# Prologue of an attention kernel: order of key, query and value products, of two loads, and of constant fills

**Trace summary.** The page is one execution under the profiler, slowest core; times in us unless marked ns, Lnnn a source line. Parts: engine busy times, 40 slices in busy tenths (PEclk is TensorE's granted clock), DMA queues, the critical chain, the costliest instruction groups (busy, mean ns, idle before and its releaser), DMA issues.

```text
span 619.5 us, 11796 instructions
## 1 busy us (share of the span) xinstructions
PE 541.5 (87%) x4378; PEld 315.6 (51%) x4378; DVE 449.4 (73%) x1000; ACT 312.9 (51%) x638; POOL 207.9 (34%) x232
## 2 busy tenths in 40 slices
PE   3768999999998956999797999999999999999462
PEld 1425566677666753778753344353535353345341
DVE  4787778778873676556676788888888888635756
ACT  1445677776777713444154454645555555542032
POOL 1300000000000422423301747667676767782100
PEclk9789999999999976999998999999999999999865
DMA  5432513644658334017120001010100000000000
GB/s 141 98 88 46 132 55 77 194 121 76 198 160 178 124 105 111 1 52 167 51 63 1 1 13 51 13 52 13 51 13 2 13 3 11 2 1 1 0 0 16
DMA packets 40480, 38.62 MB, mean 62 GB/s; under 512 B 16768, under 2 KB 32488, under 8 KB 40424
## 3 DMA queue, kind: packets, MB, share of 16 engines
q1 hardware_dynamic: 40424, 37.87, 23.4%
HBM read 26.42 MB, written 0.23 MB: 43 GB/s over the span
## 4 chain that ended last, share of the span: by engine, by line
PE 75%; DVE 15%; ACT 4%; issue 4%; POOL 1%; DVEq 0%; ACTq 0%; POOLq 0%
PE bank L1415 13%; PE bank L1348 10%; PE bank L1337 6%; PE bank L1385 6%; PE bank L1403 6%; PE bank L1387 5%; DVE mxc L716 5%; PE bank L1380 5%; PE bank L1554 5%; PE bank L1572 4%; PE bank L1330 3%; PE bank L1616 2%; PE bank L1652 2%; ACT P L1170 2%; PE bank L1310 1%
## 5 line engine op out<-in xcount | busy, mean ns | idle before, releaser
L716 DVE TENSOR_REDUCE mxc<-bank 128x1 f32<-128x500 f32 x336 | 213.9, 668 | 70.3 <-PE bank L1348 67.4
L1170 ACT ACTIVATE P<-bank 125x448 f32<-125x448 f32 x240 | 122.5, 546 | 60.4 <-PE bank L1387 38.4
L394 POOL TENSOR_TENSOR partial<-w,partial 125x448 f32<-125x448 f32 x72 | 83.7, 1188 | 11.1 <-ACT w L1170 8.4
L612 POOL TENSOR_TENSOR MB<-mx,mmask 128x224 bf16<-128x224 f32 x16 | 9.6, 600 | 218.2 <-DVE mx L722 187.0
L1385 PE MATMUL bank<-QS,KS 128*128 128x448 bf16 x192 | 69.0, 359 | 0.9 <-ACT QB L1151 0.9
L1380 PE MATMUL bank<-QS,KS 128*128 128x224 bf16 x384 | 66.1, 263 | 3.2 <-ACT P L1170 1.4
L1387 PE MATMUL bank<-QB,KS 128*128 128x448 bf16 x192 | 68.5, 357 | 0.0
L1170 ACT ACTIVATE w<-bank 125x448 f32<-125x448 f32 x96 | 49.5, 545 | 33.3 <-PE bank L1387 32.2
L1348 PE MATMUL bank<-KS,QS 128*128 128x500 bf16 x168 | 62.4, 378 | 4.1 <-DVE mxc L716 4.0
L394 POOL TENSOR_TENSOR partial<-P,partial 125x448 f32<-125x448 f32 x40 | 49.9, 1257 | 6.1 <-ACT P L1170 5.2
L1380 PEld LDWEIGHTS bank<-QS,KS 128*128 128x128 bf16 x384 | 32.6, 99 | 27.6 <-ACT P L1170 8.8
(11 more groups left out here) (211 smaller groups left out, 905.5 us busy)
## 6 DMA issues: line engine op xcount, KB each, us to landing
xT<-in_ctxT SPq DMA_DIRECT2D x16, 750.0 KB, 4.4
KS<-halves SPq DMA_DIRECT2D x48, 93.8 KB, 2.6
KS<-partial SPq DMA_DIRECT2D x32, 93.8 KB, 2.3
ctxN<-in_ctx SPq DMA_DIRECT2D x4, 750.0 KB
QS<-in_ctx SPq DMA_DIRECT2D x4, 750.0 KB
w<-in_L_ffn_w SPq DMA_DIRECT2D x2, 1024.0 KB
KS<-O SPq DMA_DIRECT2D x16, 93.8 KB, 2.2
KS<-KS SPq DMA_DIRECT2D x8, 187.5 KB, 2.5
```

The costliest lines, as they stand in the source:

```text
L394: unit.tensor_tensor(SP[:, half, :], a, other, ALU.add).then_inc(A[f"sum{half}"], 1)
L716: nc.vector.tensor_reduce(mxc[:, rt * NCH + j:rt * NCH + j + 1], bank[(c + par) % 2][:, 0:CH], AX.X, ALU.max)\
L1170: nc.scalar.activation(probabilities(L, k), score_bank[k % RING_S][0:KT, 0:HALF], ACT.Exp, scale=scale)\
```

**Timings so far.**

| what | value |
|---|---|
| median of 3 runs | 622.16 us |
| profiled execution: time, span | 621.27 us, 619.5 us |
| busy share over the span: PE, DVE, ACT, POOL | 87%, 73%, 51%, 34% |
| mean granted TensorE clock over the span | 0.945 |
| granted clock 14-20 / 20-24 / 24-30 / 30-40 us | 1.00 / 0.85 / 0.53 / 1.00 |
| busy of 6 us in 24-30 us: PE, DVE | 5.80, 3.41 us |
| busy of 6 us in 30-36 us: PE, DVE | 4.98, 5.21 us |
| first score tile (L1380) starts at | 42.48 us |
| issue of the context load of batch 0 | 6.99 us |
| median time from issue to landing of a context load, first 46 us | 5.0 us |

**Reference program.**

```
z = layernorm(x)                           # 8 x 56 x 128
q = split(z @ Wq.T + bq);  k = split(ctx @ Wk.T + bk);  v = split(ctx @ Wv.T + bv)   # 16 heads of 8
scores = einsum('bhqd,bhkd->bhqk', q, k) / sqrt(8)
x = x + tanh(g_xattn[0]) * (merge(softmax(scores) @ v) @ Wo.T + bo)
# then: mixture of 8 experts (top 2), a second cross-attention (16 heads of 64), a ternary-weight block
```

**Change tried.** SyncE issues the key weights, the key bias and the context of batch 0 ahead of the query weights. TensorE multiplies the first key piece before the token transposes, the second behind them, the third behind the first query group; the three value products come behind the query products and ahead of all score pieces; the key products of batch 1 follow pieces 10, 13 and 16 in place of 11, 14 and 17. ScalarE and VectorE take these in a matching order, and VectorE makes the masked copies of query group 3 behind the third row maximum. GpSimd's fills wait for those copies, where they waited for the first score piece.

```diff
 # SyncE
             load(ident[:], t["c_ident"], x_in, "x_in")
+            load(wkT[:], t["wkT"], k_in, "k_in")
+            load(bk0[:], ..., k_in, "k_in")
+            fetch(0)
             for r in range(3):
                 load(wq0[:, :, r, :], ..., w_in, "w_in")
                 load(bq0[32 * r:32 * r + 32, :], ..., w_in, "w_in")
             load(qmask[:], t["c_qmask"], w_in, "w_in")
-            load(wkT[:], t["wkT"], k_in, "k_in")
-            load(bk0[:], ..., k_in, "k_in")
-            fetch(0)
             load(wvT[:], t["wvT"], v_in, "v_in")
 # GpSimd
-            pool.wait_ge(A0["max_scores"], 1)
+            pool.wait_ge(E["q0_stacked"], 4)
             put("KS_pad", KS[0:96, :, :, NK:NK_PAD], 0.0)
             put("KS0", KS[96:128].rearrange("p a g n -> p (a g n)").bitcast(fp32), WORD_OF_ONES)
+            put("ones", ones[:], 1.0)
             put("VS0", values_[:].rearrange("p (m n) -> p m n", n=40)[:, :, 24:32], 1.0)
-            put("ones", ones[:], 1.0)
 # VectorE
-            v.wait_ge(w_in, counts["w_in"])
-            for g in range(4):
+            def stack_queries(g):
                 v.wait_ge(E["q0_hi"], g + 1)
                 ...
-            for c in range(NCH):
+
+            v.wait_ge(k_in, counts["k_in"])
+            for c in range(2):
                 item(A0, L0, "K", c, K0_BANK[c], 0, 0)
+            v.wait_ge(w_in, counts["w_in"])
+            stack_queries(0)
+            item(A0, L0, "K", 2, K0_BANK[2], 0, 0)
+            stack_queries(1)
+            stack_queries(2)
             for c in range(L0.nmax):
+                if c == NCH:
+                    stack_queries(3)
                 item(A0, L0, "M", c, None, 0, 0)
 # ScalarE
+            a.wait_ge(k_in, counts["k_in"])
+            item(A0, L0, "K", 0, K0_BANK[0], 0, 0)
             a.wait_ge(E["tok_tr"], 1)
             done(nc.scalar.copy(zT[:], bank[2][:, 0:TOK]), "zT_ready")
+            item(A0, L0, "K", 1, K0_BANK[1], 0, 0)
             ...
                 done(nc.scalar.activation(q0(g), q0_bank[g][:, 0:TOK], ACT.Identity, bias=bq0[:, g:g + 1]), "q0_hi")
-                if g >= 1:
+                if g == 0:
+                    item(A0, L0, "K", 2, K0_BANK[2], 0, 0)
+                else:
                     mask(g - 1)
             mask(3)
-            a.wait_ge(k_in, counts["k_in"])
-            for c in range(NCH):
-                item(A0, L0, "K", c, K0_BANK[c], 0, 0)
 # TensorE
             pe.wait_ge(x_in, counts["x_in"])
+            pe.wait_ge(k_in, counts["k_in"])
+            item(A0, L0, "K", 0, K0_BANK[0], None, 0, 0)
             pe.wait_ge(E["z_ready"], 1)
             done(tokens_transposed(z, bank[2]), "tok_tr")
+            item(A0, L0, "K", 1, K0_BANK[1], None, 0, 0)
             ...
             for g in range(4):
                 done(nc.tensor.matmul(q0_bank[g][:, 0:TOK], ...), "q0_proj")
-            pe.wait_ge(k_in, counts["k_in"])
-            for c in range(NCH):
-                item(A0, L0, "K", c, K0_BANK[c], None, 0, 0)
+                if g == 0:
+                    item(A0, L0, "K", 2, K0_BANK[2], None, 0, 0)
+            pe.wait_ge(v_in, counts["v_in"])
+            for k in range(NCH):
+                item(A0, L0, "V", k, V0_BANK[k], ("K", k, 0), 0, 0)
             pe.wait_ge(E["q0_lo"], 2)
             for c in range(L0.nmax):
                 ...
                 item(A0, L0, "M", c, None, None, 0, 0)
-                if c in (4, 6, 8):
-                    k = (c - 4) // 2
-                    if k == 0:
-                        pe.wait_ge(v_in, counts["v_in"])
-                    item(A0, L0, "V", k, V0_BANK[k], ("K", k, 0), 0, 0)
-                elif c in (11, 14, 17):
-                    k = (c - 11) // 3
+                if c in (10, 13, 16):
+                    k = (c - 10) // 3
                     pe.wait_ge(E["q0_lo"], 4)
                     item(A0, L0, "K", k, K1_BANK[k], None, 1, 1)
```

More of the change, by code:

```diff
@@ L414, in _ @@
             load(ident[:], t["c_ident"], x_in, "x_in")
[L415 to L418, removed]
             load(wkT[:], t["wkT"], k_in, "k_in")
@@ L425, in _ @@
             fetch(0)
+            for r in range(3):
+                load(wq0[:, :, r, :], t["wqT"].rearrange("d (g n) -> d g n", g=4), w_in, "w_in")
+                load(bq0[32 * r:32 * r + 32, :], t["L0_xattn_bq"].rearrange("(g p) -> p g", p=32), w_in, "w_in")
+            load(qmask[:], t["c_qmask"], w_in, "w_in")
             load(wvT[:], t["wvT"], v_in, "v_in")
```

**Predicted.** VectorE's 21 row maxima, fed by TensorE, were taken to bound the prologue; starting at about 21.2 us, they would end at 37.0 against 39.85, and nearly all of 2.85 us, less 0.3, gives 619.6 us, range 617.8 to 621.8.

**Outcome.** New time over old: 0.9961, so close to no change.

The changed kernel takes 619.32 us (median of 6 runs, 617.27 to 620.94) against 622.04 us before (6 runs, 620.22 to 622.44). The ratio on record is 0.9961, 95% interval 0.9942 to 0.9980 (the two medians alone give 0.9956): faster by 2.7 us. The profiled execution took 617.54 us, with a span of 615.7 us and a mean granted clock of 0.951; it is one of the quicker ones.

A forecast was written before the change was run, and what follows sets the result against it.

The forecast's parts named there:

- The total: Whole kernel: 619.6 us, range 617.8 to 621.8, with a chance of 0.64 for faster.
- The two halves of that sum: Prologue: VectorE starts its maxima at about 21.2 us, then reductions, fourth query group, stalls and gaps bring it to 37.0.
- Start of the maxima: Prologue: TensorE's query products at about 18.3 us, value products at 20.9, first score piece next, VectorE starts at about 21.2.
- Length of the stage behind it: Row maxima: 13.0 us of reductions, 1.5 for the fourth query group, three stalls of 0.36, about 0.2 of gaps.
- Value products out of the maxima: Row maxima: idle time mostly from 24 to 30 us, where value products share TensorE at clock 0.53; they move ahead.
- What follows keeps its length, and the gain arrives: Behind the maxima: bias row and first scores keep their length; nearly all of 2.85 us reaches the end, less 0.3.
- The late start of the fills: Prologue: the write of ones and copies of stacked keys start later, but have some 5 us to spare.
- The way to a loss: Prologue: query weights 3 to 4 us later or transposes held up, maxima after 23 us, about 623.5 us; slower 0.08.

**Why the prediction came out right, and where its steps were off.**

The main cause of the gain is that VectorE's queue ahead of the row maxima got shorter. From its first query copy to the first maximum it took 8.64 us before (14.24 to 22.88) and takes 5.49 us now (14.19 to 19.68). The 3.15 us between them, from the two timelines: two of the three low halves of keys now run in time in which VectorE waited for the first query product (1.17 us: the three took 1.94, the one that is left takes 0.77); the 0.44 us wait for ScalarE's first high half is gone; and 1.54 us of copies of query group 3, the last of the four, moved behind the third maximum. The last of these is only moved, and it is paid inside the stage of the maxima, which is as long as before (16.98 us against 16.97) because other idle time left it.

**The total.** The forecast was 619.6 us, measured 619.32; the last maximum was to be done at 37.0 us, and it is done at 36.66. The two halves of that sum were each off, in opposite directions, 1.5 us too much and 1.2 us too little, so the nearness of the total is luck. So is part of the step from there to the whole time: the end of the first attention comes 3.19 us earlier, and stages that the change does not touch moved by up to 1.3 us, in both directions, between the two profiled executions.

**Start of the maxima: mis-sized, 21.2 us forecast, 19.68 measured.** The step took TensorE as the limit, with query products at the 1.36 us they had before and the value products done at 20.9 us. It also counted about 2 us of low halves as leaving VectorE's queue, where one of the three stays in it. With key products ahead of them, the last three query products take 0.8 us each (2.42 together), and the value products are done at 19.05 us. VectorE's queue was the limit, without idle time up to the first maximum. A run that only added products without use to the kernel before, in time in which TensorE had nothing to do, settled what made them fast: four query products took 3.25 us instead of 5.44, and the first score tile came 1.43 us earlier (41.05 against 42.48). So part of what the moved key products bring is that TensorE is at work before the query products start; in the changed kernel this pays for the key product that now stands between the transposes and the first query product, since VectorE starts on query group 0 at nearly the same time (14.19 us, 14.24 before).

**Length of the stage behind it: mis-sized, 15.8 us forecast, 16.98 measured.** The forecast counted three waits of 0.36 us beside the key products of batch 1. The first of them was 1.20 us, since that product ran at a granted clock of 0.50 (1.2 GHz) and took 1.87 us instead of 1.00. The first eight maxima behind the copies of query group 3 took 5.45 us where eight at 0.62 would take 4.9, also while the clock was at 0.50.

**Value products out of the maxima: right in kind, smaller than it looked.** The idle time of 24 to 30 us before was put down to value products at the low clock. Taken out of the kernel before alone, they shorten the stage of the maxima by 1.16 us (16.97 to 15.81). Put back into the changed kernel they lengthen it by 0.29 us, or by 0.72 us if the copies of query group 3 stand ahead of the maxima again: VectorE's other work covers part of them. With both of these parts undone, and only the keys around the queries (with their load order and the later fills), the first score tile is at 40.77 us; taking the values out brings 39.63, and moving group 3 behind the third maximum 39.29. VectorE's queue started at 14.72, 14.30 and 14.19 us in these three, mostly because the first query product took more or less time from run to run; counted from the same start, of 3.19 us about 2.2 are the keys, 0.7 the values and 0.2 group 3. The shares depend on the order: with group 3 already moved, the values are worth 0.3. In whole times the intervals of these kernels overlap (ratios of 0.9976, 0.9971 and 0.9961 for the keys alone, the keys with group 3, and everything), and they rank the parts no further than that.

**What follows keeps its length, and the gain arrives: right.** From the end of the last maximum to the first score tile it is 2.63 us in both, and 3.19 us are still there at the end of the first attention, 180 us later. That stretch, from the first score tile to the end of the first attention, took 179.31 to 179.33 us in six of the eight kernels profiled here, whatever time the first tile came at. In the two where the granted clock was 0.50 already when the first tile started it took longer: 180.07 us with the values moved alone, which so lost 0.75 of its 0.94 us, and 179.71 with the fills started early.

**The late start of the fills: right that they had time, wrong that they only matter as a wait.** They end at 29.6 us, GpSimd's next work comes at 37.0 us, and the first score tile, which reads them, at 39.29 us. But this part of the change was given no price, and it has the largest: with the fills started as before, and all else changed, the first score tile came, in one run, at 43.10 us, 3.81 us later, which takes away more than the whole gain. 2.80 us of that are VectorE's three masked copies of query group 3, which took 3.63 us instead of 0.83; 0.59 us is a later start of its queue. The kernel before did not meet this, since its fills began at 21.54 us, when all masked copies were done. The Trainium skill, "SBUF — State Buffer", section "Who interferes with whom", says that VectorE in a two-port mode and GpSimd take a shared pair of ports for a whole instruction and that the other one is fully blocked, and that reductions never contend on this chip. By that rule the trace agrees: a copy of 0.33 us lasted 2.56 us and ended as the fill did, and the maxima beside the same fill kept 0.62 us. That the copies ran in such a mode is taken from the rule; no run here shows it by itself.

**The way to a loss: did not come.** It was that the query weights or the token transposes come late because of the context and the first key product. The query weights, behind 750 KB of context, were not waited for: the first query product started at 12.35 us, released by the transposed tokens and the key product ahead of it. The first key product started at 7.72 us, released by the context, and did not hold the transposes (9.77 us against 9.86). A cost that was not foreseen did no harm in this execution either: ScalarE's table load now stands behind the first key product (1.28 us from 9.81 us), and the transposed tokens reach SBUF at 12.20 us instead of 11.40, but TensorE was in the second key product until then. The margin is thin: in the run with the early fills the context released the first key product at 8.02 us, 0.30 us later, and the table load, the transposed tokens and the first query product (12.65 us) all came 0.30 us later with it.

What stays open: the load order was not undone by itself; that it is needed was only read from the trace (the first key product is released by the context's landing). The share of the keys is what is left when the other parts are undone, with that load order and the later fills in it. And the spread of the changed kernel's own times, 617.27 to 620.94 us, is larger than the gain; the mean granted clock goes from 0.951 at the short end to 0.945 at the long one.

**What to carry to other kernels.**

Where a stage waits for a full queue on one engine, look ahead of that queue for time in which the engine waits for its first input, and fill it with work that needs only inputs which can be loaded earlier; reordering inside the full queue brought 0.2 us here. When TensorE's products take double time at the start of a kernel, see whether useful products can go ahead of them: here two key products did, and VectorE's queue started no later for it (14.19 us against 14.24). Before moving VectorE's SBUF-to-SBUF copies in time, look at what GpSimd writes in that stretch: a fill off the critical path held them up for 2.8 us.

**What the runs showed of the hardware.**

- TensorE's products start at half speed, and the granted clock of the records does not show it there. In the kernel before half a query product took 0.75 us from 12.4 us on, and 0.38 us from 16.1 us on, with a granted clock of 1.00 in all these rows. That is the ratio of the two levels: a key product took 1.87 us at a granted clock of 0.50 and 1.00 us at 1.00, and the first one of the changed kernel, at 7.72 us, took 2.00 us in rows that say 1.00. With products on TensorE from 3.65 us on, half a query product took 0.38 us from the start. The Trainium skill, "TensorE: Matmul & The Clock Gate", Part 1, says that the array starts gated at 1.2 GHz and that activity releases it, and that the moment differs from run to run. The traces agree: the first query product of kernels that are the same up to it took 0.99 us in one and 1.62 us in another. In three traces a slower first query product (1.27 to 1.62 us) made VectorE's queue start 0.3 to 0.6 us later.
- The granted clock fell to 0.50 after TensorE had little to do while VectorE made copies (in the changed kernel 1.14 us busy from 20 to 22 us and not at all from 22 to 22.5, and 0.50 from 23 us on), and stayed there until 29 us although TensorE was at work again from 23.86 us. In the kernel whose values alone were moved ahead TensorE was busy throughout 18 to 22 us, and the clock was 1.00 until 26 us, where it had fallen by 23 before; its next fall came earlier than before instead (0.50 at 40.0 us, against 43.5).
- GpSimd's fills held up VectorE's bf16 copies with both sides in SBUF, 2556 and 884 ns against 330 ns, and left reductions from a bank and a low half from a bank as they were (one run).
